# Placing the last token group's router and the counting product between units of the shared expert's first products

**Trace summary.** One profiled execution on the slowest core, in us unless ns is written; L12 is line 12 of the kernel. 1 busy time (PEld: TensorE's weight loads), 2 busy tenths in 40 slices (PEclk: granted clock), 3 DMA queues, 4 the chain that ended last, 5 costly groups with the idle time before them and its releaser, 6 DMA issues.

```text
span 993.3 us, 39451 instructions
## 1 busy us (share of the span) xinstructions
PE 915.0 (92%) x16050; PEld 742.6 (75%) x16050; DVE 683.1 (69%) x1765; ACT 465.8 (47%) x1197; POOL 381.0 (38%) x602
## 2 busy tenths in 40 slices
PE   4999999999756899999999999999878889999998
PEld 3777777777524788888888888888646569999976
DVE  5888788898875466666666666666558685555536
ACT  1323223232555655555555555555544525555541
POOL 6232222322486172222332242224047415666640
PEclk9999999999957999999999999999869898999999
DMA  7001400000001011111111111110047101222216
GB/s 255 25 21 59 151 4 4 5 3 5 3 1 48 3 50 54 55 64 66 61 50 51 51 51 51 51 50 3 2 152 288 43 8 60 79 76 76 76 66 238
DMA packets 29904, 60.96 MB, mean 61 GB/s; under 512 B 6000, under 2 KB 22480, under 8 KB 26416
## 3 DMA queue, kind: packets, MB, share of 16 engines
q1 hardware_dynamic: 25136, 48.00, 13.7%
q0 software_dynamic: 3744, 10.23, 3.0%
q10 hardware_dynamic: 864, 0.36, 0.2%
HBM read 49.27 MB, written 9.31 MB: 59 GB/s over the span
## 4 chain that ended last, share of the span: by engine, by line
PE 74%; issue 8%; DVE 7%; ACT 5%; POOL 4%; DMA 1%; DVEq 1%; ACTq 0%; POOLq 0%
PE psum L833 18%; PE psum L1611 7%; PE psum L909 7%; PE psum L260 6%; PE psum L896 3%; PE psum L282 3%; PE psum L1474 3%; PE psum L297 3%; PE psum L306 3%; PE psum L924 3%; ACT x_p L993 2%; PE psum L234 2%; PE psum L272 2%; PE psum L748 2%; PE psum L875 2%
## 5 line engine op out<-in xcount | busy, mean ns | idle before, releaser
L993 ACT ACTIVATE x_p<-x_s,x_nmax 128x257 f32<-128x257 f32 x256 | 127.4, 500 | 98.9 <-DVE x_nmax L1026 98.9
L1057 DVE COPY x_pT<-psum 128x512 f32<-128x512 f32 x128 | 88.2, 689 | 56.7 <-PE psum L909 54.9
L1026 DVE CUSTOM_DVE_ANT_0 x_s<-psum,x_mask 128x257 f32<-128x257 f32 x256 | 94.3, 423 | 41.2 <-PE psum L896 40.5
L1082 POOL TENSOR_TENSOR x_ctx1l<-x_ctx,x_ctx1h 128x2064 fp32r<-128x2064 f32 x8 | 36.8, 4602 | 146.2 <-ACT x_ctx1h L776 146.2
L909 PE MATMUL psum<-ident,x_p 128*128 128x128 f32 x512 | 80.4, 280 | 5.7 <-ACT x_p L993 1.8
L909 PEld LDWEIGHTS psum<-ident,x_p 128*128 128x128 f32 x512 | 58.3, 141 | 17.2 <-ACT x_p L993 15.7
L1714 POOL DMA_INDIRECT moe_outs<-me_out,me_goal x39 | 55.0, 1411 | 41.8 <-DVE me_out L1683 41.8
L1082 POOL TENSOR_TENSOR x_ctx0l<-x_ctx,x_ctx0h 128x2064 fp32r<-128x2064 f32 x7 | 32.2, 4603 | 100.5 <-ACT x_ctx0h L776 100.5
L924 PEld LDWEIGHTS psum<-x_v,x_pT 128*32 128x32 f32 x4096 | 48.0, 112 | 29.5 <-DVE x_pT L1057 18.6
L1011 DVE TENSOR_SCALAR x_k<-psum,x_bk 128x258 f32<-128x258 f32 x128 | 57.6, 481 | 15.1 <-PE psum L833 15.1
L924 PE MATMUL psum<-x_v,x_pT 128*32 128x16 f32 x4096 | 60.6, 186 | 0.0
(11 more groups left out here) (295 smaller groups left out, 2775.9 us busy)
## 6 DMA issues: line engine op xcount, KB each, us to landing
x_ctx<-in_ctx SPq DMA_DIRECT2D x16, 1032.0 KB, 4.8
me_w<-in_moe_w SPq DMA_DIRECT2D x8, 1024.0 KB, 12.0
me_got<-moe_outs SPq DMA_DIRECT2D x8, 512.0 KB, 7.5
x_mask<-in_mask SPq DMA_DIRECT2D x16, 128.5 KB, 4.4
x<-in_x SPq DMA_DIRECT2D x4, 512.0 KB, 7.9
sm_cT<-in_ctx SPq DMA_DIRECT2D x16, 128.0 KB, 2.3
moe_rows<-me_xw SPq DMA_DIRECT2D x4, 512.0 KB, 3.3
me_ws<-in_moe_ws SPq DMA_DIRECT2D x1, 1024.0 KB, 4.8
```

Of the source, the lines that this page charges most:

```text
L993: nc.scalar.activation(x1_p[:, n, :], x1_s[:, rg, :], ACT.Exp, bias=x1_nmax[:, par, n:n + 1], scale=-1.0, accum_out=x1_sum[:, par, n:n + 1 ...
L1026: nc.vector.tensor_tensor_reduce(out=x1_s[:, rg, :], in0=psum[:, 2 + rg, 0:SK], in1=x1_mask[par][:, b, :], scale=1.0, scalar=-2 * MASKED, ...
L1057: nc.vector.tensor_copy(x1_pT[:, c].rearrange("p r k s -> p (r k s)"), psum[:, 6, :]).then_inc(x1["pT_ready"], 1)
L1082: eng.tensor_tensor(low[:], x1_ctx[:], high[:].bitcast(F32), ALU.subtract).then_inc(x1["ctx_split"], 1)
```

**Starting point.**

| | us |
|---|---|
| three runs | 996.66, 996.68, 994.87 |
| median of the runs | 996.66 |
| the profiled execution, device time | 995.07 |
| its span in the trace | 993.3 |
| PE busy | 915.0 (92%) |
| DVE busy | 683.1 (69%) |
| ACT busy | 465.8 (47%) |
| POOL busy | 381.0 (38%) |

**Task.**

```python
router_logits = flat @ router_w + router_b
router_probs = softmax(router_logits, axis=-1)
topk_probs, topk_idx = top_k(router_probs, 2)
weights = zeros_like(router_probs).at[arange(T)[:, None], topk_idx].add(topk_probs)
sh = gelu(flat @ sw1 + sb1)
shared_out = sh @ sw2 + sb2
h1 = gelu(einsum('td,edh->teh', flat, rw1) + rb1[None])
expert_out = einsum('teh,ehd->ted', h1, rw2) + rb2[None]
mixed = einsum('ted,te->td', expert_out, weights)
return shared_out + mixed
```

**Modification.** PE's stream takes the router of the last group apart and puts it between the units of the shared expert's first products. New order: units 0 and 1 of group 0, both turnings of group 3, unit 2, the router's product, unit 3, units 0 and 1 of group 1, counting, units 2 and 3 of group 1, `shared_down(0)`, one of four units of `shared_down(1)` (before: two of four), list, the rest of it. The second turning of group 3 writes PSUM bank 5 instead of bank 6, and the wait for the copy of the first is dropped for it.

ACT's stream follows: two Gelus of group 0, the takes of group 3, the third Gelu, Exp table, Exp, Gelu table, the fourth Gelu, and then `down_high(1)` as before. DVE, POOL and SP keep their streams. No arithmetic and no transfer is added or removed.

```diff
         me_outs = nc.dram_tensor("moe1_outs", ((TOP * NT + SLOTS) * P, D), F32).ap()
         NG = NT // TG
 
-        def turned_tokens():
-
-            return psum[:, 6, :]
+        def turned_tokens(g, v):
+
+            return psum[:, 5 if (g, v) == (NG - 1, 1) else 6, :]
 
         def logits():
             return psum[:, 7, 0:NT * E].rearrange("p (t e) -> p t e", t=NT)
...
 
         def moe_turn(pe, g, v):
             ready(pe, "norm_ready", U * g + 2 * v + 2)
-            if g + v > 0:
+            if g + v > 0 and (g, v) != (NG - 1, 1):
                 ready(pe, "xT_ready", PAIRS * g + v)
             for n in range(2):
                 for k in range(KC):
-                    mm = nc.tensor.transpose(turned_tokens()[:, (n * KC + k) * P:(n * KC + k + 1) * P],
+                    mm = nc.tensor.transpose(turned_tokens(g, v)[:, (n * KC + k) * P:(n * KC + k + 1) * P],
                                              me_xn[:, U * g + 2 * v + n, k * P:(k + 1) * P], ident[:])
             mm.then_inc(me["xT_done"], 1)
 
...
             n = PAIRS * g + v
             ready(act, "xT_done", n + 1)
             nc.scalar.activation(me_xT[:, :, n * 2 * P:(n + 1) * 2 * P].rearrange("p k (u s) -> p k u s", u=2),
-                                 turned_tokens().rearrange("p (u k s) -> p k u s", u=2, k=KC),
+                                 turned_tokens(g, v).rearrange("p (u k s) -> p k u s", u=2, k=KC),
                                  ACT.Copy).then_inc(me["xT_ready"], 1)
 
         def moe_exp(act):
...
                 return psum[:, 4 + tau, 0:D]
             return psum[:, (4 if gr == 0 else 2) + tau // 2, (tau % 2) * D:(tau % 2) * D + D]
 
-        def shared_up(pe, gr):
+        def shared_up(pe, gr, units):
             if gr == NG // 2:
                 ready(pe, "acc_ready", NT // 2)
-            for m in range(HM):
+            for m in units:
                 if gr > 0:
                     ready(pe, "h_ready", HM * (gr - 1) + m + 1)
                 for k in range(KC):
...
         def shared_and_list(pe):
             moe_group(pe, NG - 2)
             pe.wait_ge(mx["x_updated"], NT)
-            shared_up(pe, 0)
-            moe_group(pe, NG - 1)
-            shared_up(pe, 1)
+            shared_up(pe, 0, range(2))
+            for v in range(PAIRS):
+                moe_turn(pe, NG - 1, v)
+            shared_up(pe, 0, range(2, 3))
+            moe_logits(pe, NG - 1)
+            shared_up(pe, 0, range(3, HM))
+            shared_up(pe, 1, range(2))
             count_tokens(pe)
+            shared_up(pe, 1, range(2, HM))
             shared_down(pe, 0, range(HM))
-            shared_down(pe, 1, range(HM // 2))
+            shared_down(pe, 1, range(1))
             list_tokens(pe)
-            shared_down(pe, 1, range(HM // 2, HM))
+            shared_down(pe, 1, range(1, HM))
 
         def shared_late(pe):
             ready(pe, "s_h_ready", SLOTS)
...
             ready(pe, "sT_ready", SLOTS)
             groups = range(NG // 2, NG)
             for gr in groups:
-                shared_up(pe, gr)
+                shared_up(pe, gr, range(HM))
             for gr in groups:
                 late_down(pe, gr)
 
...
             ready(act, "high_ready", 1)
             nc.scalar.activation(me_place[:, :, 0], me_at, ACT.Copy, scale=me_row1[:, 0:1]).then_inc(me["place_ready"], 1)
 
-        def shared_scalar(act, groups):
+        def shared_scalar(act, groups, units=range(HM)):
             for gr in groups:
-                for m in range(HM):
+                for m in units:
                     if gr > 1:
                         ready(act, "down_done", gr - 1)
                     ready(act, "up_done", HM * gr + m + 1)
...
             for v in range(PAIRS):
                 moe_take(act, NG - 2, v)
             down_high(act, 0)
-            shared_scalar(act, [0])
+            shared_scalar(act, [0], range(2))
             for v in range(PAIRS):
                 moe_take(act, NG - 1, v)
+            shared_scalar(act, [0], range(2, 3))
             moe_exp(act)
             nc.scalar.preload_act_table(ACT.Gelu)
+            shared_scalar(act, [0], range(3, HM))
             down_high(act, 1)
             shared_scalar(act, [1])
             tokens_place(act)
```

**Forecast.** The chain lies mostly on PE, but around the change the finishing of the list was taken as the bound. Gains of 6.2 us up to the gather and 2.2 at the slots' start sum to 8.4: 987.5 us, range 984.9 to 991.6.

**After the run.** The kernel now needs 0.59% less time.

The changed kernel takes 991.3 us in the median (988.42 to 991.99, 6 runs), the kernel before 996.67 (992.64 to 998.63, 6 runs) beside it. The ratio is 0.9941, with a 95% interval of 0.992 to 0.9963, so 5.9 us (3.7 to 8.0) are gained. The forecast was faster, 987.5 in a range of 984.9 to 991.6. The direction is right and the time lies 0.3 us inside the upper end of the range: about two thirds of the forecast gain came.

A forecast was written before the change was run, and what follows sets the result against it.

The forecast's parts named there:

- The list sets the stage: Around the change, what matters is when the token list is finished; PE's other work there is filling.
- Its own sign: A gather later than 811 would mean that PE or the Exp came late, and the forecast would be wrong.
- Part 1: The last group's router moves up on PE: gates start at about 787.6 instead of 791.30, 3.7 us earlier.
- Part 2: The counting moves up on PE: 2.5 us more, counts 6.2 us earlier in all, PE waiting some 0.7 us.
- Exp: On ACT, Exp is wanted at 788.6 and its table is ready at 787.8, so the load has 0.8 us to spare.
- Part 3: Between count and list, PE and DVE meet within 0.3 us, so the gather moves by the full 6.2 us.
- Part 4: At the slots' start PE keeps its full clock: 6.35 us to the first exact product instead of 8.59, gaining 2.2.
- The first: Rival: the slots start at the slow clock all the same, only 6.2 us gained, say 989.7 us; chance 14%.
- The second: Rival: the clock falls within the interleaved stretch, gain 7.3 or 5.1 us, about 989.7 us; chance 8%.
- The slower rival: Rival: PE waits 0.3 us in each of 39 slots, costing 11.7 us against 8.4 gained, 1000.0 us; chance 4%.

The follow-up runs named there:

- split_two: The changed kernel with two units of `shared_down(1)` ahead of the list again instead of one; ratio to the kernel before 0.9971, median 992.61 us.
- count_only: The kernel before with only the counting moved up and one unit of `shared_down(1)` ahead of the list, router and Exp as before; ratio 0.9973, median 991.85 us.
- one_unit_first: The changed kernel with the last group's router parts one unit of the shared expert earlier, on PE and ACT; median 989.83 us.
- router_only: The changed kernel with counting back behind all of `shared_up(1)` and two units of `shared_down(1)` ahead of the list; ratio to the kernel before 0.9998, median 995.53 us.
- before_again: The kernel before, unchanged, traced a second time in one run; first exact product 48.02 us after the last group's normalising starts.
- exp_behind: The changed kernel with Exp and its table load behind the fourth Gelu instead of ahead of it; median 994.68 us, ratio to the kernel before 0.9986.
- filled_gaps: The changed kernel with six unread transposes on PE behind each turning of group 2; median 986.78 us, ratio to the kernel before 0.9911.

**Why the prediction was right, point by point.**

*The list sets the stage.* Right. The gather follows the counts after 15.53 to 15.56 us in 12 of the 14 traces (16.94 in split_two, where the list was late, 16.18 in count_only, where the clock was low behind the counting), and behind the first exact product the profiled pair takes the same time to 0.02 us. Between gates and counts a delay passes on or is taken up, as one_unit_first and router_only show.

*Its own sign.* The prediction says that a gather later than 811 would show that PE or the Exp came late, and that the forecast is then wrong. The gather came at 811.80. So by its own sign the working failed in one place, although the time fell into the range. It was PE that came late: to the router's product, in part 1.

*Part 1, gates 3.7 us earlier.* This is the step that failed in the profiled pair, and the term was mis-sized: 1.7 us (789.63 against 791.30). The forecast let "PE and DVE arrive together", with the streams unchanged up to unit 1's end at 782.98. The streams were, but their time wasn't: with the clock at 0.50 in the router of group 2 PE came to the first unit at 780.17 instead of 777.88, and the logits reached DVE 2.19 us after it was free. Filling the gaps ahead brought the gates to 7.74 us after the normalising, 7.8 in the forecast. Against before_again, which entered the stage with the same clock as the changed kernel, the gates gained 3.85 us.

*Part 2, 2.5 us at the counting.* Right: DVE's wait went from 3.29 to 0.81 us, and PE's new wait was 0.65 us, 0.7 in the forecast. But the two parts were written as a sum of gains that stand for themselves, and apart they gave 0 (1.8 us either way) and 2.7 us (0.7 to 4.7).

*Exp.* Right in size: the load had 0.67 us to spare where 0.8 was computed, and Exp in the old place costs 2.87. The 1.38 us of draining that the Trainium skill adds (ScalarE: Activation LUTs, section What ACT_TABLE_LOAD costs) would have made Exp late by 0.7 us, by an estimate from that figure. No row shows it: where the operation behind a load waits for nothing else it starts 0.01 to 0.02 us after it (Exp in exp_behind, Gelu 3 in the changed kernel), and the changed kernel's Exp, which stood ready for 0.67 us, is put down to DVE.

*Part 3.* Right: with one unit ahead of the list nothing waits, with two it is 1.4 us. The gather follows the counts after 15.55 us in both kernels.

*Part 4, 2.2 us at the slots' start.* Right for the profiled pair (8.59 to 6.40, 6.35 computed) and for the price of the low clock there. Wrong as a gain to be had in every execution: before_again starts its slots at the full clock in 6.39 us. What lies behind both this and part 1 is that the forecast took all from one trace of the kernel before, in which the clock was up until nearly 778 and down at the slots; 6.2 us for the list counted on the first and 2.2 on the second. The two traces of the kernel before took 47.87 and 48.02 us in all, with the loss at different places; the changed kernel lost 2.1 to 2.2 on entry in both of its own. Taking its 41.66 and 41.50 us from these leaves 6.2 to 6.5, not 8.4. That the changed kernel reaches the forecast's landmarks once the clock is up on entry, filled_gaps shows; why the clock was down there in its other traces stays open.

*The rivals.* The first (only 6.2 us are gained) comes nearer in number, 989.7, for a different reason: the slots start warm, and the 2 us are lost ahead of the gates. The second, the clock falling within the interleaved stretch, didn't come in either trace. So that 991.3 lies within the range is in part luck: the upper end, 991.6, was put there for these two losses together, and neither came. The Trainium skill (TensorE: Matmul & The Clock Gate, section A second HAM failure mode: psum-queue depth-cycling) names short idling between groups of products as what makes the clock oscillate. The rows of this case agree with that in part: in the old order, where waits of 0.78 and 0.92 us stand between groups, the clock fell in three traces of five; in the new order, which has fewer such waits, it held in all nine. So the page didn't speak for this rival, as the prediction has it. The slower rival fell: the loop behind the first exact product took 165.69 us against 165.67.

Open stays how often each place costs the clock in the executions that were only timed, and why single times scatter over 10 us.

**What to carry to other kernels.**

Two moves can be worth little one by one (0 and 2.7 us here) and 5 to 6 us together, so work out for each edit which engine comes last at the next meeting point. Put small, waiting steps of a chain between dense units of other work, and keep the chain's partner on the other engine (here Exp) ahead of whatever waits for the dense work. Before a gain that rests on PE's clock is added to a sum, look at a second execution of the same code: what one profile shows as slow at one place may stand elsewhere in the next.

**What the runs showed of the hardware.**

Idle time of about 2.5 us ahead of the slots was followed by the low clock in one execution of the kernel before (3.79 us for 16 first products) and not in another (2.03 us), with the same code. The low clock lasted 13 us on entry (about 770 to 783) although PE was busy for 6.44 of the 8 us from 770 to 778; with the gaps of 0.78 us filled (7.92 of 8 busy) the full clock was back at 775. Twelve unread transposes gained 2.2 us in the trace of the changed kernel (3 to 4 by the times, less surely), and none that shows in the kernel before. A wait of 2.38 us for the picks was followed by the low clock in count_only (1.22 us for the counting), one of 3.50 us in exp_behind was not (0.71 us).
